# ScalarE in place of VectorE for the second layer norm's scale and shift, and one wait less for GpSimd, in a state-space block with routed experts

**Profiler page.** How to read it: one execution, slowest core, us unless ns; L and a number is a source line. 1 busy time by engine, 2 the same in 40 slices (tenths; PEclk the granted TensorE clock), 3 DMA queues, 4 the chain that set the end, 5 groups by cost and what they waited for, 6 DMA issues and landing times.

```text
span 1097.8 us, 20576 instructions
## 1 busy us (share of the span) xinstructions
PE 767.0 (70%) x6820; PEld 676.2 (62%) x6820; DVE 987.9 (90%) x1509; ACT 614.9 (56%) x813; POOL 682.1 (62%) x287
## 2 busy tenths in 40 slices
PE   3467667766767686868677767676766632699995
PEld 1256566566657575756666666655756631699995
DVE  2499999999999999999999999999999976488885
ACT  4778586757675666557755766576634301233331
POOL 1057666665875577569755966696669453257665
PEclk9679789987988888889886988898788875799998
DMA  2400220051114111311231134103301535444441
GB/s 64 155 20 2 94 85 21 3 154 63 42 60 134 60 48 59 143 43 48 72 130 43 60 74 137 48 36 96 134 8 51 170 104 176 127 131 139 129 139 63
DMA packets 79564, 92.36 MB, mean 84 GB/s; under 512 B 8144, under 2 KB 64800, under 8 KB 79520
## 3 DMA queue, kind: packets, MB, share of 16 engines
q1 hardware_dynamic: 73120, 74.44, 22.5%
q0 software_dynamic: 6400, 17.34, 4.2%
HBM read 66.79 MB, written 20.77 MB: 80 GB/s over the span
## 4 chain that ended last, share of the span: by engine, by line
DVE 64%; issue 14%; PE 9%; DMA 3%; SPq 3%; ACT 2%; DVEq 2%; POOL 2%; POOLq 0%; ACTq 0%
DVE h L1055 45%; DVE diag L885 5%; PE drive L1399 2%; PE y L1412 2%; DVE stat L874 2%; DVE h L972 1%; DVE e_dt L898 1%; PE y L1338 1%; POOL sorted_d L535 1%; DMA h<-mod_rows_d 1%; DMA decay<-sorted_d 1%; DVE du_parts L914 1%; DVEq L1127 1%; DVE dt L903 1%; DVE zs L944 1%
## 5 line engine op out<-in xcount | busy, mean ns | idle before, releaser
L587 POOL TENSOR_TENSOR h<-h,c_rep 128x2048 f32<-128x2048 f32 x125 | 510.3, 4083 | 303.2 <-DVE h L1055 82.6
L1055 DVE TENSOR_TENSOR_SCAN h<-decay,drive 128x512 f32<-128x512 f32 x512 | 580.6, 1198 | 11.0 <-PE drive L1318 8.1
L648 ACT ACTIVATE decay<-dt,a_neg 128x1024 f32<-128x1024 bf16 x256 | 279.1, 1144 | 83.1 <-DVE h L1055 83.0
L1318 PE MATMUL drive<-diag,duT 128*128 128x128 bf16 x2048 | 173.8, 237 | 203.0 <-DVE h L1055 201.1
L1338 PE MATMUL y<-ident_f,h 128*128 128x128 f32 x2048 | 306.8, 315 | 1.1 <-DVE h L1061 0.8
L1338 PEld LDWEIGHTS y<-ident_f,h 128*128 128x128 f32 x2048 | 285.2, 167 | 12.1 <-issue 5.7
L1318 PEld LDWEIGHTS drive<-diag,duT 128*128 128x128 bf16 x2048 | 136.8, 107 | 241.7 <-DVE h L1055 216.4
L609 POOL DMA_INDIRECT out<-h2T,ids x72 | 90.0, 1250 | 65.6 <-DVE h2T L1155 48.8
L535 POOL DMA_INDIRECT sorted_d<-h,slot_i x64 | 72.3, 1130 | 39.7 <-DMA h<-mod_rows_d 17.0
L835 ACT ACTIVATE u<-drive 128x512 f32<-128x512 f32 x72 | 43.0, 597 | 85.0 <-PE drive L1399 84.4
L885 DVE TENSOR_TENSOR diag<-ident_pair,bT 128x2048 bf16<-128x2048 bf16 x64 | 76.0, 1211 | 1.8 <-ACT bT L742 1.8
(11 more groups left out here) (149 smaller groups left out, 820.9 us busy)
## 6 DMA issues: line engine op xcount, KB each, us to landing
c_rep<-c_rows_d SPq DMA_DIRECT2D x64, 512.0 KB, 5.6
decay<-sorted_d SPq DMA_DIRECT2D x72, 128.0 KB
decay<-sorted_d SPq DMA_DIRECT2D x72, 64.5 KB
x_sb<-x_in SPq DMA_DIRECT2D x9, 512.0 KB, 3.6
x<-x_in SPq DMA_DIRECT2D x8, 512.0 KB, 5.2
h<-x SPq DMA_DIRECT2D x8, 512.0 KB, 3.9
h<-mod_rows_d SPq DMA_DIRECT2D x16, 256.0 KB, 11.5
diag<-w_fc_in SPq DMA_DIRECT2D x8, 256.0 KB, 6.3
```

The costliest lines, as they stand in the source:

```text
L587: pool.tensor_tensor(hk, hk, c_rep[:, pair, :, :], ALU.mult).then_inc(s_hc, 1)
L648: last = act.activation(decay[:, DECAY_SLOT[k], s, :], dt[:, half, :], ACT.Exp, scale=a_neg[:, half, 2 * pair + s:2 * pair + s + 1])
L1055: last = dve.tensor_tensor_scan(h[:, k % H_RING, s, t0], decay[:, DECAY_SLOT[k], s, t0], pairs[:, :, s], 0.0, ALU.mult, ALU.add)
L1318: last = pe.matmul(drive[:, b, n * 2 * BLK:(n + 1) * 2 * BLK], duT[:, half, b * BLK_B + n, :], diag[:, pair, b * BLK_B + n, :], start=True ...
```

**Timings so far.**

- time, median of 3 runs (lowest to highest): 1101.32 us (1100.98 to 1101.82)
- the profiled execution: its own time, and its span: 1099.98 us, 1097.8 us
- VectorE (DVE) busy: 987.9 us, 90%
- TensorE (PE) busy: 767.0 us, 70%
- GpSimd (POOL) busy: 682.1 us, 62%
- ScalarE (ACT) busy: 614.9 us, 56%
- granted TensorE clock, mean over the span: 0.852 of full speed
- chain that ended last, by engine: VectorE 64%, issue 14%, TensorE 9%, DMA 3%
- chain that ended last, by line: scans L1055 45%, diagonal builds L885 5%, norm L972 1%
- VectorE scans, L1055: 512 of 1198 ns, 580.6 us
- GpSimd products, L587: 125 of 4083 ns, 510.3 us

**Task.**

```python
x: [16, 512, 128] f32                       # sa, ca, ga, sb, cb, gb: modulation per batch row
h = layernorm(x) * (1 + ca) + sa
x_in, z = split(bf16(h) @ in_proj_w.T)
x_conv = silu(causal_depthwise_conv(x_in, conv_w, conv_b))
dt_raw, B, C = split(x_conv @ x_proj_w.T)   # 64, 16, 16 columns
delta = softplus(dt_raw @ dt_proj_w.T + dt_proj_b)
for t in range(512):                        # per batch row, 256 channels, 16 states
    hs = exp(delta[t] * A) * hs + (delta[t] * x_conv[t]) * B[t]
    y[t] = sum(hs * C[t])
x = x + ga * ((y + x_conv * D_skip) * silu(z)) @ out_proj_w.T
h = layernorm(x) * (1 + cb) + sb            # its (x - m) / sqrt(v + eps) is where the change acts
e = argmax(h @ router_w.T)                  # 8 experts
x = x + gb * (relu(h @ expert_fc[e]) ** 2) @ expert_proj[e]
```

**Change tried.** The eight scale-and-shift operations leave VectorE's queue and stand in ScalarE's at part 11, ahead of the bias of the next chunk's delta. VectorE's stamping of the row numbers moves from part 11.5 to part 11, ahead of scan 11. GpSimd's product 10 loses one of its waits.

```diff
@@ vector_done (GpSimd)
                 if k == 10:
                     if prepare:
                         pool.wait_ge(s_diag, PAIRS * (i + 1) + 2)
-                    if finish:
-                        pool.wait_ge(s_xn2, i)
                 if k == 11 and finish:
                     pool.wait_ge(s_used, 16 * i)
@@ finish_part (ScalarE)
                 if k == 9.5:
                     inverse_std(f, mv2, rstd2, s_mv2, s_lnv2, s_rstd2)
+                if k == 11:
+                    if not known(f, 1):
+                        act.wait_ge(s_scat, 16 * TT * f)
+                    apart(act)
+                    normalise(f, x1, h2[:, :, 0:D], rstd2, shift2, s_shift2, s_xn2)
@@ finish_part (VectorE)
                 if k == 10.5:
                     shifts(f, mv2, rstd2, shift2, s_rstd2, s_shift2)
                 if k == 11:
-                    apart(dve)
                     if not known(f, 1):
                         dve.wait_ge(s_scat, 16 * TT * f)
-                    dve.wait_ge(s_shift2, f + 1)
-                    for t in range(TT):
-                        last = dve.tensor_scalar(h2[:, t, 0:D], x1[:, t, :], rstd2[:, t:t + 1], shift2[:, t:t + 1],
-                                                 ALU.mult, ALU.add)
-                    last.then_inc(s_xn2, 1)
-                if k == 11.5:
-                    dve.wait_ge(s_xn2, f + 1)
-                    if not known(f, 1):
                         dve.wait_ge(s_used, 16 * f)
                     dve.tensor_copy(h2[:, :, D:HEAD].bitcast(I32), number[:, :].unsqueeze(2)).then_inc(s_number, 1)
                     dve.wait_ge(s_number, f + 1)
                     dve.tensor_scalar(number[:, :], number[:, :], float(CT), None, ALU.add).then_inc(s_used, 16)
```

**Effect.** The edit cost 0.85% of the run time.

The changed kernel takes 1110.99 us (1109.16 to 1112.37), the kernel before, on the same chip, 1101.57 us: 9.4 us more, a ratio of 1.0085 with a 95% interval of 1.0067 to 1.0102. The profiled execution took 1109.16 us, its span is 1107.4 us.

What follows compares the result with a forecast made beforehand. VectorE was taken to bound the kernel through the scans, busy 90% of the span. About +10 us over six turns, +1.5 us in turn 7 and perhaps 2 us saved in turn 8 gave about +9.5 us: 1111 us, range 1104 to 1117.

Steps and rivals of the forecast that it cites:

- The race at the start: Behind the last diagonal build: GpSimd's product starts 0.08 us after it, VectorE's row-number update about 0.25 us after it.
- The loss of a turn: Turns 1 to 6: update holds VectorE until about 4.16 us after the build, losing 1.6 to 1.7 us each.
- Turn 7: Turn 7, with no diagonal build ahead: a loss of about +1.5 us.
- Turn 8: Turn 8: ScalarE's copy of the norm work, free of GpSimd, saves perhaps 2 us of the 5.18 us.
- The other side: Update precedes product or isn't blocked: seven turns save 2.1 us each, 2 us behind them; about 1085 us; faster 0.13.

**Why the prediction was right, and where one step of it missed.**

- **The cause.** The kernel became slower because GpSimd's product behind scan 10, freed from its wait, started 0.1 us before VectorE's eight-element update of the row numbers, and the update then waited until the product was over: 3.98 us instead of 0.17 us in each of six turns. With one wait added to the changed kernel, so that this product starts after the update, and nothing else changed, it took 1082.88 us, against 1099.45 us of the kernel before on the same chip. So the move of the norm to ScalarE and of the row numbering ahead of scan 11 is worth 16.6 us where GpSimd still waits, and doing without a wait cost more than that.
- **The wait alone.** With only GpSimd's wait taken away, and the norm left on VectorE, the kernel took 1126.38 us, 26.9 us more than before: one of VectorE's eight scale-and-shift operations waited for the product in each turn, and 5.90 us went by instead of 2.13 us. So the early product costs 3.8 us a turn here as in the changed kernel, though it is another operation that it holds up. That is why -16.6 and +26.9 us add up to +10.3 us, near the +9.4 us of the whole change; the two are not parts of it, as the blocked operation differs.
- **The race at the start.** This step held. It was forecast from one build and product of the kernel before that the product would start 0.08 us after the build and the update 0.25 us after it. In the changed kernel the product starts 0.08 us after the build's end (756.71, 756.79), the update 0.19 us after it (756.90). The update ended 4.17 us behind the build; 4.16 us was forecast.
- **The loss of a turn.** 1.6 to 1.7 us was forecast for each of six turns; turn 6 lost 1.56 us from the builds to the end of scan 12. VectorE's operations follow each other there without a gap in which it could have been made up.
- **Turn 7: the size held by luck, the place was wrong.** This is the step that missed. The update was expected to be blocked there too, +1.5 us. It was not: it took 0.17 us. The shift ahead of it (two small inputs, 128x8) was blocked by two products in a row, 6.70 us instead of 2.60 us, and the turn lost 1.83 us. Either way one more product of 4.1 us stands in VectorE's way and the norm's 2.1 us are saved, so the sizes come out alike; and that the total came within 0.1 us of the forecast is luck too. With the row numbering put back behind scan 11 and the rest of the change kept, only this loss remained: the shift took 6.36 us, and the kernel 1086.95 us.
- **Turn 8.** "Perhaps 2 us" saved was forecast; in the last turn, from the DMA that releases the norm to the logits, 10.27 us became 8.24 us, as ScalarE's eight operations took 3.18 us beside a GpSimd memset, where VectorE's had taken 5.18 us. In the two kernels that keep the change but make product 10 wait for the update, or put the row numbering back behind scan 11, ScalarE's eight took 3.18 us as well, but this stretch 9.05 us, 1.2 us less than before. There TensorE's 16 router matmuls took 3.58 us instead of 1.95 us: they ran at a granted clock of 0.50 (1.2 GHz), those of the changed kernel and of the kernel before at 0.98 to 1.00 (2.4 GHz). So the norm gives back 2 us, but not all of it reached the logits in every kernel.
- **The other side**, the case that the update isn't held up, was put at about 1085 us, some 16 us below the kernel before. Where it was not held up, because the product waited for it, the kernel took 1082.88 us, 16.6 us below the kernel before on the same chip.

The Trainium skill (page "SBUF — State Buffer", section "Who interferes with whom") describes the pair of ports that VectorE and GpSimd share as an exclusive lock: a VectorE operation in a mode that uses both ports for a single input, or one with two inputs in SBUF beside a GpSimd operation that reads SBUF, fully blocks behind a GpSimd operation that began first. The trace agrees with that rule: the update, with one input, ended 0.02 us after the product, the shift, with two, 0.03 us after the second product, while the scans, which read one input from SBUF and one from PSUM, took 1196 ns on average, as before (1198 ns). That the update runs in such a mode is not shown by any run here. The same section says that ScalarE never waits on another engine. The trace agrees: in the changed kernel the new operations took 482 ns on average, those of the first norm 479 ns, and with a product beside nearly all of them, in turn 7 of the kernel where product 10 waits, eight took 3.19 us.

**What to carry to other kernels.**

A wait on an engine that is not the bottleneck can be a guard: before it is removed, look at what the bottleneck engine will be doing in the time in which the freed operation now runs, down to operations of 0.2 us. When an operation moves off the critical engine, look again at what the other engines start beside what remains; here a wait that delays one product by about half a microsecond a turn turned +9.4 us into -16.6 us. Let a long GpSimd operation start just behind the small VectorE operations, beside those that the trace shows running next to it undisturbed.

**What the runs showed of the hardware.**

- A VectorE operation that waited for GpSimd was not served first when the product ended. In turn 7 of the changed kernel the shift had waited since 859.26, product 9 ended at about 861.9, and product 10, right behind it, ran before the shift: 6.70 us for eight elements a partition, and 6.36 and 6.72 us in two other kernels. In the kernel whose product 10 waits for the stamping, only product 9 stood in the way (836.12 to 840.19), and the shift took 2.35 us.
- A product can also get in between VectorE operations that follow each other every 0.26 us (2.13 us for eight). With only GpSimd's wait taken away, the first of eight took 0.33 us, the product started at 657.24, 0.15 us after it, and the second of the eight ended at 661.45, when the product was over.
- A GpSimd memset, which reads no tensor, holds VectorE up as well. In turn 8 of the changed kernel the cast of eight row numbers took 3.50 us instead of 0.17 us and ended at 917.79, just after the memset (917.75). In the kernel before, one of the eight scale-and-shift operations took 3.58 us beside it, which is why they took 5.18 us there.
- Only one side paid: the product itself took 4.05 to 4.12 us in all five kernels, whether an operation of VectorE was waiting for it or not.
